# Middle of a routed feed-forward kernel: rows zeroed in 32-bit elements, the up table's sum after block 13, its pieces split from there on, first products ahead of scalings

## What was changed

On TensorE the sum over the up table's squares goes from behind block 18 to behind block 13. On ScalarE the rounding of the up table's eight pieces begins behind block 14, and is spread to block 28. On VectorE, `build(2)`, which stood ahead of the scale's chain, goes behind the first two scalings; the first products, builds 3 and 4 and the scalings are put in a new order. On GpSimd the two halves of the rows (128x4096 float16 each) are zeroed as 128x2048 float32, and the second half is zeroed behind the subtraction of piece 2, where it stood behind the sixth block of the MLP before.

```diff
--- before.py
+++ after.py
@@ -45,6 +45,7 @@
 LANES = 4
 A_LANES = 2
 PER_GROUP = 2 * BUILD * NI
+ROW_WORDS = NQ * PER_GROUP // 2
 NQUARTER = P // QUARTER
 
 
@@ -228,8 +229,8 @@
 
 
         DOWN_AFTER, TABLES_AFTER = (3, 7), 7
-        DOWN_SUM_AFTER, UP_SUM_AFTER = 1, 18
-        UP_PIECE_AFTER = (17, 18, 20, 22, 23, 25, 27, 29)
+        DOWN_SUM_AFTER, UP_SUM_AFTER = 1, 13
+        UP_PIECE_AFTER = (14, 15, 16, 18, 20, 23, 25, 28)
         SCATTER_AFTER = (9, 11, 19, 20, 23, 24, 28, 30)
         SCATTERS_AFTER_UP = (0, 0, 0, 2)
         EXP_AFTER = 3
@@ -1155,31 +1156,31 @@
             dve.wait_ge(sem("up_largest"), 2)
             dve.wait_ge(sem("squares"), 9)
             dve.tensor_reduce(col(mx + UP), col(SQUARES + 4, 4), AX_X, ALU.add).then_inc(sem("upw_squared"), 1)
-            build(2)
             link = chained("upw_chain")
             dve.wait_ge(sem("e_summed"), 2)
             root_scales(UP, 1, link, bank(TABLE_SUM_BANK)[:, 1:2])
             link(dve.tensor_scalar(col(EXP_OUT), col(pw + DN), 1.0 / 16, None, ALU.mult))
             link(dve.scalar_tensor_tensor(col(EXP_OUT), col(EXP_OUT), 1.0 / W_SCALE, col(pw + UP), ALU.mult, ALU.mult))
             emb_scaled(NDOWN)
+            emb_scaled(NDOWN + 1)
+            build(2)
+            emb_scaled(NDOWN + 2)
             product(0)
-            emb_scaled(NDOWN + 1)
             product(1)
-            emb_scaled(NDOWN + 2)
+            emb_scaled(NDOWN + 3)
+            build(3)
+            product(2)
             g_lo(0)
-            product(2)
-            emb_scaled(NDOWN + 3)
             product(3)
             g_lo(1)
             emb_scaled(NDOWN + 4)
-            build(3)
+            build(4)
+            product(4)
             g_lo(2)
+            product(5)
             g_lo(3)
-            product(4)
             emb_scaled(NDOWN + 5)
-            product(5)
             emb_scaled(NDOWN + 6)
-            build(4)
             emb_scaled(NDOWN + 7)
             g_lo(4)
             g_lo(5)
@@ -1239,17 +1240,20 @@
                 pool.wait_ge(sem("hit"), 3)
                 pool.tensor_tensor(hit_key[1], hit[1], topf[:, 1].unsqueeze(2).to_broadcast([P, NQ * HEADS, 8, 8]), ALU.mult).then_inc(sem("second_keys"), 1)
 
+            def zero_rows(n):
+                pool.wait_ge(sem("sim_full") if n == 0 else sem("topped"), 8 if n == 0 else 2)
+                pool.memset(one_hot[:, n * ROW_WORDS:(n + 1) * ROW_WORDS], 0.0).then_inc(sem("a_zero"), 1)
+
             for c in range(NIC):
                 h_lo(c)
                 if c == 2:
                     emb_lo(0)
-                if c in (4, 6):
-                    n = (c - 4) // 2
-                    pool.wait_ge(sem("sim_full") if n == 0 else sem("topped"), 8 if n == 0 else 2)
-                    pool.memset(a_sb[:, n], 0.0).then_inc(sem("a_zero"), 1)
+                if c == 4:
+                    zero_rows(0)
             emb_lo(1)
             select()
             emb_lo(2)
+            zero_rows(1)
             emb_lo(3)
             emb_lo(4)
             emb_lo(5)
```

## The computation

```python
sim = jnp.einsum('pbthn,hkpn->pbthk', q, keys)
sx, ix = jax.lax.top_k(sim[0], 8)
sy, iy = jax.lax.top_k(sim[1], 8)
...
scores, pk = jax.lax.top_k(all_scores, 8)
indices = jnp.take_along_axis(all_indices, pk, axis=-1)
down = down_embed[indices]            # table of 4096 x 256
up = up_embed[indices]                # table of 4096 x 256
w = jnp.einsum('btd,bthkd->bthk', hidden_states, down)
w = jax.nn.silu(w) * jax.nn.softmax(scores, axis=-1)
experts_states = jnp.einsum('bthk,bthkd->btd', w, up)
mlp = jax.nn.silu(hidden_states @ Wg.T) * (hidden_states @ Wu.T) @ Wd.T
return mlp + experts_states
```

## Where the time went without the edit

| | before |
|---|---|
| time, median of 3 runs | 223.0 us (222.81 to 223.83) |
| profiled execution: its time / span of its slowest core | 224.03 / 221.8 us |
| spans of the 8 cores | 218.2 to 221.8 us |
| TensorE matmul busy | 199.4 us (90%) |
| VectorE busy | 162.6 us (73%) |
| ScalarE busy | 125.7 us (57%) |
| GpSimd busy | 83.9 us (38%) |
| chain that ended last | PE 50%, DVE 33%, issue 8%, DMA 3%, POOL 2%, ACT 2% |
| busy of 12 us, 116 to 128 us | PE 12.00, DVE 2.75, ACT 8.81, POOL 4.36 |
| busy of 12 us, 128 to 140 us | PE 9.75, DVE 11.23, ACT 9.87, POOL 6.97 |
| granted TensorE clock | 0.81 from 80 to 170 us, 0.75 from 170 to 180, 0.95 from 180 to 195, 1.00 after it |

### Its profile

The page is one execution under the profiler, slowest core; times in us unless marked ns, Lnnn a source line. Parts: engine busy times, 40 slices in busy tenths (PEclk is TensorE's granted clock), DMA queues, the critical chain, the costliest instruction groups (busy, mean ns, idle before and its releaser), DMA issues.

```text
span 221.8 us, 3317 instructions; the slowest of 8 cores (218.2 to 221.8 us)
## 1 busy us (share of the span) xinstructions
PE 199.4 (90%) x1202; PEld 127.8 (58%) x1202; DVE 162.6 (73%) x373; ACT 125.7 (57%) x169; POOL 83.9 (38%) x43
## 2 busy tenths in 40 slices
PE   7499997969999998998999959995899699869995
PEld 2368984423444444736564435633488578759884
DVE  1746576389999969989923099999999999896200
ACT  2594455659469869947699569729644230333100
POOL 0230000007834899591233348456424602303300
PEclk9998857877888888888888888888888869999999
DMA  5999992009910002100121000010100021020000
GB/s 140 229 315 343 324 338 101 0 0 297 386 78 1 0 18 53 27 0 1 47 50 47 0 0 0 3 47 1 47 3 0 0 50 35 18 71 27 24 0 24
DMA packets 7040, 17.45 MB, mean 79 GB/s; under 512 B 1456, under 2 KB 4272, under 8 KB 5616
## 3 DMA queue, kind: packets, MB, share of 16 engines
q1 hardware_dynamic: 6752, 16.98, 24.8%
q10 hardware_dynamic: 272, 0.26, 0.4%
HBM read 14.10 MB, written 0.52 MB: 66 GB/s over the span
## 4 chain that ended last, share of the span: by engine, by line
PE 50%; DVE 33%; issue 8%; DMA 3%; POOL 2%; ACT 2%; SPq 1%; DVEq 0%
PE psum L343 22%; PE psum L533 8%; DVE late L1084 6%; PE psum L429 5%; DVE embs L284 4%; DVE scaled L1098 4%; DVE small L1048 3%; PE psum L409 3%; PE psum L365 2%; DVE scaled L1084 2%; DMA embs<-in_x 2%; PE psum L390 2%; PE psum L519 2%; PE psum L399 2%; DVE one_hot L1057 2%
## 5 line engine op out<-in xcount | busy, mean ns | idle before, releaser
L343 PE MATMUL psum<-small,embs 128*128 128x512 f16 x192 | 52.6, 436 | 0.0
L1231 POOL TENSOR_TENSOR embs<-scaled,embs 128x1024 f16<-128x1024 f32 x16 | 36.5, 2287 | 34.5 <-ACT embs L569 34.4
L533 PE MATMUL psum<-embs 128*128 128x256 f16 x384 | 47.2, 287 | 2.7 <-POOL embs L284 1.9
L533 PEld LDWEIGHTS psum<-embs 128*128 128x128 f16 x384 | 39.1, 103 | 9.4 <-issue 2.0
L569 ACT ACTIVATE embs<-scaled 128x1024 f16<-128x1024 f32 x22 | 23.3, 1057 | 23.9 <-DVE scaled L1084 12.7
L343 PEld LDWEIGHTS psum<-small,embs 128*128 128x128 f16 x192 | 20.5, 109 | 25.9 <-issue 25.7
L686 ACT ACTIVATE zone<-psum,small 128x512 f32<-128x512 f32 x32 | 21.1, 682 | 8.0 <-PE psum L343 8.0
L519 PE MATMUL psum<-one_hot 128*128 128x128 f16 x256 | 18.8, 230 | 7.5 <-DMA one_hot<-small 2.7
L343 PE MATMUL psum<-small,late 128*128 128x512 f16 x96 | 25.4, 436 | 0.0
L519 PEld LDWEIGHTS psum<-one_hot 128*128 128x128 f16 x256 | 17.4, 113 | 11.3 <-issue 7.4
L569 ACT ACTIVATE embs<-late 128x512 f16<-128x512 f32 (+2 forms) x20 | 12.5, 630 | 17.5 <-DVE late L1084 17.5
(11 more groups left out here) (148 smaller groups left out, 304.9 us busy)
## 6 DMA issues: line engine op xcount, KB each, us to landing
embs<-in_down SPq DMA_DIRECT2D x4, 1024.0 KB, 20.9
embs<-in_up SPq DMA_DIRECT2D x4, 1024.0 KB, 10.5
one_hot<-small SPq DMA_DIRECT2D x32, 64.0 KB, 2.0
zone<-in_wg SPq DMA_DIRECT2D x1, 1024.0 KB, 10.4
zone<-in_wu SPq DMA_DIRECT2D x1, 1024.0 KB, 11.3
zone<-in_wd SPq DMA_DIRECT2D x1, 1024.0 KB, 14.3
zone<-in_wq SPq DMA_DIRECT2D x1, 512.0 KB, 9.2
late<-small SPq DMA_DIRECT2D x16, 32.0 KB, 1.9
```

What stands on the lines that cost most here:

```text
L343: last = pe.matmul(dst, stat(s, k), mov(m, k), start=(n == 0), stop=(n == 3 * ks - 1))
L533: last = pe.matmul(bank(UP_BANK[c % 2])[:, 0:D], g_s[:, c % 2, m, i, :], up_w(w, i), start=(i == 0 and (m, w) == HALVES[0]), stop=(i == NI ...
L1231: pool.tensor_tensor(parts[:, m, 1], scaled[:, m % NSCALED], parts[:, m, 0], ALU.subtract).then_inc(sem("emb_lo"), 1)
```

## A guess before measuring

VectorE was taken as the late engine, with TensorE's waits setting the gain: 6.1 us from waits, 0 from zeroing, less 0.6 for the clock, so 5.5 us less: 217.5 us, range 214.8 to 221.0.

## Timing with the edit

Slower: a run takes 2.1% more time than it did.

The changed kernel takes 228.5 us (median of 10 runs, 227.2 to 229.4), against 223.7 us for the kernel before beside it: a ratio of 1.021, 95% interval 1.018 to 1.023. It is slower, where 5.5 us less was forecast. The profiled execution took 228.86 us; its cores span 223.7 to 227.0 us, at mean granted clocks of 0.82 to 0.83 (before 218.2 to 221.8 us, at 0.84 to 0.85).

The account below looks back on a forecast made before the run.

Parts of the forecast that it names:

- TensorE's first three waits: Waits before the up products, 2.25, 2.53 and 0.81 us, together 5.6 us; all taken as gained.
- keep their number: VectorE's scalings, products and rows after the up table's sum were said to stay the same in count.
- a sum that comes 8.0 us earlier: Up table's sum, taken five blocks sooner at 1.6 us each, was to come at 119.4 instead of 127.3 us.
- the fourth rows' wait for two scatters: A wait in VectorE's new order, named as a reason not to count the whole 8.0 us; no size given.
- its strongest case against: VectorE stands at fourth rows or a scaling, first scatters' banks wait, low clock reaches the tail: 224.5 us; slower 0.05.
- The term for the early sum: Gain on TensorE from the sooner up table's sum: 6.1 us, three waits whole plus about half a microsecond.
- half a microsecond of later ones: Part counted as gained from TensorE's 1.86 us wait before the second chunk and 1.70 us before a late scatter.
- The zeroing: GpSimd's 3.5 us a half to fall by about half, second half before a piece; 0 us net, at most 1 either way.
- The clock: At 0.81 until about 177 us, 1.00 from 183; denser matmuls could hold it low longer, costing 0.6 us.

## Review

### Why the prediction was wrong

The prediction forecast 217.5 us, 5.5 us less; the change made the kernel 2.1% slower, 228.5 against 223.7 us, outside its range of 214.8 to 221.0.

**The main cause is where three builds of rows (the one-hot operands of the scatters) stand in VectorE's list: ahead of scalings that ScalarE waits for.** Each engine works through its list in order. ScalarE was to round a piece of the up table behind block 16, 18, 20 and 23, ahead of the next block's SiLU, and each time it waited for VectorE's scaling of that piece: four waits, 17.9 us in all, where four such waits had taken 10.9 us. While it waited no SiLU freed a bank, and no product was rounded, so TensorE could neither go on with the down blocks nor scatter: it waited 4.59, 2.50 and 3.50 us in a stretch where it had waited 5.6 us before, and ran part of the matmuls behind these waits at a lower clock. With the three builds alone put back where they had stood (the first ahead of the scale's chain, the others behind the fifth and the seventh scaling), the same kernel took 12.0 us less (cores at a clock near 0.83) to 14.7 us less (near 0.94), and was faster than the kernel before, by 7.0 us core against core.

**Two things held the builds up, and each has its share.**

- Build 2 stood beside GpSimd. Its four operations took 2.4 us before and 8.0 us after, because the two scalings put ahead of it let ScalarE hand GpSimd three pieces without a pause (6.84 us on GpSimd), and each of VectorE's first three operations lasted until a piece was done (2.35 us, and 4.50 us for two). Put back alone, ahead of the scale's chain, where GpSimd mostly idles, it brought 3.5 to 4.4 us. The Trainium skill has a rule for this in "SBUF — State Buffer", section "Who interferes with whom": a VectorE instruction with two SBUF inputs contends with a GpSimd instruction that reads SBUF, and whichever comes second waits for the other. The trace agrees: a build operation with two SBUF inputs took 0.42 us by itself and 2.35 us beside pieces of 2.28 us each.
- Builds 3 and 4 need a bank of rows that scatters 3 and 5 have read. VectorE stood 3.11 and 5.05 us for them, with the next scaling behind it, and the scatter after those needs products that stand behind the build too: TensorE, VectorE and ScalarE waited in turn for one another. Put back alone behind the fifth and seventh scaling, they brought 7.1 to 7.8 us.

Alone the two parts bring 10.6 to 12.2 us, and together 12.0 to 14.7: with one of them left, part of the gain turns into a longer wait at it.

**The step that failed** is the one that took TensorE's first three waits, 5.6 us, as gone whole, on the ground that VectorE's scalings, products and rows "keep their number" behind a sum that comes 8.0 us earlier. In the changed kernel 10.6 us of waits stood there, and the matmuls behind them took 4.0 us more at a lower clock: the stretch from block 13 to the up products grew by 9.0 us. The prediction counted what VectorE does, and not which of it others wait for, in which order. It named the fourth rows' wait for two scatters, which became 5.05 us, and gave it no term. It named this stop as its strongest case against, with a low clock into the tail, at 224.5 us and with a chance of 0.05 for slower; the stop came, the low clock in the tail did not, and at 228.5 us the kernel lay beyond even that. It did not set ScalarE's new list against VectorE's, which would have shown that the rounding behind block 16 needs a scaling that stands behind a build. (127.3 less 8.0 is 119.3 us, not 119.4; nothing hangs on it.)

**The term for the early sum had the right sign and was too large.** The prediction took as the gain 5.6 us of waits ahead of the up products and half a microsecond of later ones. With the sum alone moved, and no list reordered, the kernel took 215.5 us (one run) beside 219.7, and 3.6 us less core against core, so 3.6 of 6.1 us; the stretch from block 13 to the up products was 4.4 us shorter. The wait ahead of the third scatter went; at the higher clock 3.75 us before a later one stayed.

**The zeroing** was put at nothing net. It was 1.7 us less core against core (213.4 against 215.1 us), though the ratio of the times, 0.994 (0.985 to 1.002), leaves it open. One half of the zeroing took 1.80 us instead of 3.51, as forecast. The second half now stands ahead of a piece whose subtraction held VectorE's last index operation for 2.16 us, but at the lower clock TensorE waited only 0.18 us for the tables, where it had waited 0.92. At the higher clock that wait came to 2.64 to 2.79 us with the zeroing alone changed, where it was at most 1.12 with the old zeroing, but a wait of 4.14 us for the MLP's last low part was gone.

**The clock** was to cost 0.6 us in the tail by staying low. It cost nothing there (from the up products to the end 60.1 us, before 61.6), and more in the middle: behind the first wait it was 0.53 for 6 us, and 0.51 when the changed kernel ran again on another chip, which is near the lower of TensorE's two levels, 1.2 GHz. The 4.0 us of slower matmuls in the changed kernel are part of the loss, but they follow from the waits: with the builds put back no wait in this stretch is over 2.2 us, and no scatter there takes over 1.5 us. A loss of 3.6% where the cores stand at the same mean clock rules it out as the first cause. "TensorE: Matmul & The Clock Gate" of the Trainium skill, in its part on the HAM clock gate, has the array's clock gated when it idles and released by activity; the trace agrees in the order of events (4.59 us idle, then a scatter at 1.87 instead of 1.22 us).

**The other parts of the 7.0 us.** Of what the kernel gains with the builds put back, the early sum is worth 3.6 and the zeroing 1.7 us alone, which leaves about 1.7. With VectorE's whole list of before and all the rest changed, the gain was only 2.8 us (212.3 against 215.1). From the sum, behind block 13, to the up products that kernel took 39.6 to 40.5 us on cores at the higher clock; with the early sum alone it was 36.2 to 37.0, and with the builds put back and the first products behind the scalings 35.8 to 35.9. So by this stretch ScalarE's early split is itself a loss of about 3 us unless the products make way for the scalings that it waits for. What stays open is whether it brings anything at all beyond the early sum and the zeroing: a kernel with these two, and with both lists as before, was not run.

### What to carry to other kernels

When work is moved earlier on one engine, write down for each engine that waits on it what stands ahead of that work in its list; an instruction that waits for a third engine must not stand ahead of one that a second engine blocks on. Set the lists of all engines side by side at the moved point, and not only the sum of their busy times. An early release also changes who runs beside whom: a block of small operations that was cheap beside an idle GpSimd took 3.4 times as long (8.0 against 2.4 us) beside a busy one.

### What the runs showed of the hardware

- A memset by GpSimd of the same bytes took 3.51 us as 4096 float16 and 1.80 us as 2048 float32 elements a partition: between these two its time goes by elements, not by bytes.
- VectorE operations of 0.3 to 0.4 us were held to the end of GpSimd's piece, 2.35 and 2.16 us, and two of them in a row took 4.50 us. The size did not matter: one with operands of 128x1, 0.16 us by itself, took 1.88 us.
- Cores of one chip stood at 0.94 or at 0.83 of the full clock in the same execution. The kernel before was 5.5 us shorter at the higher clock (220.2 us at 0.84, 214.7 at 0.94 on another chip), the changed kernel only 2.1 us (224.5 and 222.4): its waits were longer there, 13.5 us instead of 10.6.
